# Third cross attention: probabilities and keys transposed by transfers within SBUF instead of by TensorE

## What was changed

Probabilities are no longer transposed by TensorE. ScalarE writes their high halves and VectorE their low halves in SBUF, untransposed, and two transposing transfers per unit, issued on SyncE's queue, write them transposed (two buffers). Keys are no longer transposed either: the halves of the normed rows, made by GpSimd in blocks by feature chunk, are transposed by four transfers per sample. The latents stand in the last block of rows, put there by a transfer, so that they need no products of their own; the last context row, the 1665th key, is still transposed by TensorE. The score buffer is single where it was double. VectorE applies the rows' norm with scale and offset, in two operations per tile of 256; before, it applied the norm alone and GpSimd scale and offset (but for the first sample).

```diff
+                def turn_keys(b):
+                    if b >= 2:
+                        sp.wait_ge(scores_made, R * (b - 1))
+                    for half, (to, made) in enumerate(((kh, rows_high), (kl, rows_low))):
+                        sp.wait_ge(made, NP_ * (b + 1))
+                        for c in range(NC):
+                            sp.dma_start(to[:, b % 2, c, 0:ODD].rearrange("p (m n) -> p m n", n=P),
+                                         rows2[:, b % 2, half, c, :, :].rearrange("p m n -> p (m n)"), transpose=True).then_inc(keys_turned, 16)
+                def turn(u):
+                    sp.wait_ge(p_high, u + 1)
+                    if u >= 2:
+                        sp.wait_ge(sums_made, u - 1)
+                    sp.dma_start(pth[:, u % 2, :, :], ph[:], transpose=True).then_inc(high_turned, 16)
+                    sp.wait_ge(p_low, u + 1)
+                    sp.dma_start(ptl[:, u % 2, :, :], pl[:], transpose=True).then_inc(low_turned, 16)
...
 # TensorE, a unit
-                    turn(0)
-                    turn(1)
...
-                        scores(b + (r + 2) // R, (r + 2) % R, 0)
-                    for g in range(2, TG):
-                        turn(g)
...
+                    if u + 2 < U:
+                        scores(u + 2)
                     if u > 0:
                         turn_means(u - 1)
+                    for group, of in fills(b, r):
+                        prepare(group, of)
+                    pe.wait_ge(high_turned, 16 * (u + 1))
+                    pe.wait_ge(sums_copied, u)
                     for m in range(KT):
...
+                        nc.tensor.matmul(PS[:, ACC, :], pth[:, u % 2, m, :], rows2[:, b % 2, :, :, m, :], start=(m == 0), stop=False)
+                    pe.wait_ge(low_turned, 16 * (u + 1))
+                    for m in range(KT):
+                        last = nc.tensor.matmul(PS[:, ACC, 0:D], ptl[:, u % 2, m, :], rows2[:, b % 2, 0, :, m, :], start=False,
                                                 stop=(m == KT - 1))
...
 # ScalarE
+                def high(u):
+                    act.wait_ge(exp_done, u + 1)
+                    if u > 0:
+                        act.wait_ge(high_turned, 16 * u)
+                    nc.scalar.activation(ph[:], sc[:, 0:ODD], ACT.Copy).then_inc(p_high, 1)
...
 # VectorE
+                def low(n):
+                    dve.wait_ge(p_high, n + 1)
+                    if n > 0:
+                        dve.wait_ge(low_turned, 16 * n)
+                    v.tensor_tensor(pl[:], sc[:, 0:ODD], ph[:], ALU.subtract).then_inc(p_low, 1)
+                def unit(b, r):
+                    u = b * R + r
+                    if u > 0:
+                        make_means(u - 1)
+                    if u + 2 < U:
+                        score(u + 2)
+                    for group, of in fills(b, r):
+                        prepare(group, of)
+                    beside(b, r)
+                    if u + 2 < U:
+                        weigh(u + 2)
+                        low(u + 2)
```

More of the change, by code:

```diff
@@ L1389, in inverse, with weigh @@
         rsqrt(self.k.nc, link, norm.rstd[:], norm.var[:], norm.tmp[:])
-    def first(self, dve, link, parts):
+    def weigh(self, dve, link, b, j):
         v, norm, vec = self.k.nc.vector, self.norm, self.vec
         dve.wait_ge(self.vec_loaded, 32)
[L1395 to L1406, removed]
+        at = lambda t: self.rows[:, b % 2, t, :]
+        m = self.parts[j]
+        odd = [KT] if m[-1] == KT - 1 else []
+        for t in list(m) + odd:
+            last = v.scalar_tensor_tensor(at(t), at(t), norm.mv[:, t, 0:1], vec["g1"][:], ALU.subtract, ALU.mult)
+        link(last)
+        for t in odd:
+            v.scalar_tensor_tensor(self.last_row[:, b % 2, :], at(t), norm.rstd[:, t:t + 1], vec["b1"][:], ALU.mult,
+                                   ALU.add).then_inc(self.last_made, 1)
+        for t in m:
+            last = v.scalar_tensor_tensor(at(t), at(t), norm.rstd[:, t:t + 1], vec["b1"][:], ALU.mult, ALU.add)
+        last.then_inc(self.rows_made, 1)
 def layer_1_ffn(k):
@@ L1479, in _ @@
                 k.l2x_rows.inverse(link)
-                k.l2x_rows.first(dve, link, range(4))
+                for j in range(4):
+                    k.l2x_rows.weigh(dve, link, 0, j)
                 st.wait(dve, "projected")
@@ L3503, in layer_2_xattn @@
-    POST_BANK = T_BANK + 1
+    cols = column_groups(KEYS)
+    PREP, POST_BANK, ACC = (4, 6), 5, 7
     VALUES_AT = 7
-    NT1 = KT + 1
-    FIRST_BANKS = 6
-    LAT_BANK, Q_BANK, EARLY = 6, 2, 4
+    LAT_BANK, Q_BANK = 0, 2
     X_ = lambda r: ("X", r, 0)
-    K_ = lambda c, j: ("K", c, j)
     Q_ = lambda c, j: ("Q", c, j)
[L3512 to L3518, removed]
@@ L3528, in layer_2_xattn @@
-    made_as = {(0, g): i for i, g in enumerate(opening)}
-    made_as[1, X_(0)] = G
+    ODD_KEY = ("O", 0, 0)
+    opening = [(ODD_KEY, 0), (Q_(0, 0), 0), (Q_(1, 0), 0)]
+    early = [[(X_(0), 1), (X_(1), 1)], [(X_(2), 1), (X_(3), 1)]]
+    first_fills = {0: [(X_(4), 1), (Q_(0, 1), 0)], 1: [(Q_(1, 1), 0), (X_(5), 1)], 2: [(X_(6), 1), (X_(7), 1)], 3: [(Q_(0, 0), 1)],
+                   4: [(Q_(1, 0), 1), (ODD_KEY, 1)], 5: [(Q_(0, 1), 1)], 6: [(Q_(1, 1), 1)]}
+    later_fills = {2: [Q_(0, 0)], 3: [Q_(1, 0)], 4: [ODD_KEY], 5: [Q_(0, 1)], 6: [Q_(1, 1)]}
@@ L3530, in layer_2_xattn, with fills @@
+    def fills(b, r):
+        if b == 0:
+            return first_fills.get(r, [])
+        return [(g, b + 1) for g in later_fills.get(r, [])] if b + 1 < B else []
+    made_as = {(b, g): i for i, (g, b) in enumerate(opening + early[0] + early[1])}
     for b_ in range(B - 1):
         for r_ in range(R):
-            for place_ in range(3):
-                for g_, of_ in fills(b_, r_, place_):
-                    made_as[of_, g_] = len(made_as)
+            for g_, of_ in fills(b_, r_):
+                made_as[of_, g_] = len(made_as)
@@ L3536, in ready @@
     def ready(b, r):
-        groups = [
-            g for g in opening + late_queries if (g[0] == "Q" and g[2] == r // HALF_R) or (g[0] == "K" and r == 0)]
+        groups = [Q_(c, r // HALF_R) for c in range(NC)] + ([ODD_KEY] if r == 0 else [])
         return 1 + max(made_as[b, g] for g in groups)
[L3542 to L3546, removed]
@@ L3555, in layer_2_xattn @@
+    rows_high, rows_low, tokens_put, keys_turned = (k.sem(f"l2x_{s}") for s in ("rows_high", "rows_low", "tokens_put", "keys_turned"))
     q_blocks = k.sem("l2x_q_blocks")
@@ L3578, in layer_2_xattn @@
         qtl = sb("qtl", [P, NC, R, P], F16)
[L3579 to L3582, removed]
+        rows2 = sb("rows2", [P, 2, 2, NC, KT, P], F16)
+        mask8 = sb("mask8", [P, KEYS], U8)
         bias = sb("bias", [P, KEYS])
[L3584 to L3587, removed]
+        sc = sb("sc", [P, KEYS])
+        gb = [sc[:, j * D:(j + 1) * D] for j in range(2)]
         rmax = sb("rmax", [P, 2])
         shift = sb("shift", [P, 2])
[L3590 to L3594, removed]
+        rsum = sb("rsum", [P, 4])
+        inv = sb("inv", [P, 4])
+        last_p = sb("last_p", [P, 4])
         last_mean = sb("last_mean", [P, D])
@@ L3598, in layer_2_xattn @@
         tick = sb("tick", [1, 1])
[L3599 removed]
+        x_ticks = sb("x_ticks", [1, R])
+        one = sb("one", [P, KT])
         norm = Norm(k, c_, "l2x_norm")
[L3601 removed]
         for layer in ("l1x", "l1a", "l1f"):
@@ L3618, in _ @@
                 sp.dma_start(wkT[:], chunked(ins["L2_xattn_Wk_t"])).then_inc(loaded["k"], 16)
+                sp.wait_ge(mask_set, 1)
                 load_mask(0)
+                sp.wait_ge(tokens_low, 1)
+                put_tokens(0)
+                turn_keys(0)
                 for to, n in ((wv, "Wv"), (wo, "Wout")):
                     sp.dma_start(to[:], chunked(ins["L2_xattn_" + n])).then_inc(loaded["rest"], 16)
[L3622 to L3629, removed]
+                turn(0)
+                turn(1)
+                for b in range(B):
+                    for r in range(R):
+                        u = b * R + r
+                        if b + 1 < B and r == 1:
+                            sp.wait_ge(bias_made, b + 1)
+                            load_mask(b + 1)
+                            put_tokens(b + 1)
+                            if 0 < b:
+                                sp.wait_ge(prep_made, made_as[b, ODD_KEY] + 1)
+                                sp.wait_ge(rows_low, NP_ * (b + 1))
+                                sp.wait_ge(last_made, b + 1)
+                        if b + 2 < B and r == 1:
+                            src.load(sp, b + 2)
+                        if b + 1 < B and r == 4:
+                            turn_keys(b + 1)
+                        if u + 2 < U:
+                            turn(u + 2)
             @block.gpsimd
@@ L3653, in split_high @@
-                def split_high(b):
+                    p = S if j == NP_ - 1 else P
+                    at = slice(m[0], m[-1] + 1)
```

(128 more changed lines are left out.)

405 lines of the change are left out of this document (118 added, 287 removed).

## The program it belongs to

```python
def _L2_xattn_ref(x, latents, mask, g1, b1, g2, b2, Wq, Wkv, Wout):
    ...
    xn = layer_norm(x, g1, b1)
    ln_lat = layer_norm(latents, g2, b2)
    q = ln_lat @ Wq
    kv = jnp.concatenate([xn, ln_lat], axis=1) @ Wkv
    k, v = jnp.split(kv, 2, axis=-1)
    ...
    weight = jnp.einsum('bhld,bhnd->bhln', q * scale, k * scale)
    ...
    weight = jnp.where(full_mask[:, None, None, :], weight, neg)
    weight = jax.nn.softmax(weight.astype(jnp.float32), axis=-1).astype(q.dtype)
    out = jnp.einsum('bhln,bhnd->bhld', weight, v)
    out = out.transpose(0, 2, 1, 3).reshape(b, l, heads * dim_head)
    return out @ Wout
```

## Baseline

| | before |
|---|---|
| median of 3 runs | 2842.51 us (2841.0 to 2850.33) |
| the profiled execution's own time | 2840.28 us |
| its span | 2838.6 us |
| TensorE matmul busy in the span | 2480.7 us (87%) |
| VectorE busy | 1703.8 us (60%) |
| ScalarE busy | 1222.1 us (43%) |
| GpSimd busy | 972.3 us (34%) |
| first and last score reduction of the third cross attention (line 4018) start at | 985.6 and 1725.9 us |

### Profiler output for the unedited kernel

One profiled execution on the slowest core, in us unless ns is written; L12 is line 12 of the kernel. 1 busy time (PEld: TensorE's weight loads), 2 busy tenths in 40 slices (PEclk: granted clock), 3 DMA queues, 4 the chain that ended last, 5 costly groups with the idle time before them and its releaser, 6 DMA issues. The chain is left out here.

```text
span 2838.6 us, 47491 instructions
## 1 busy us (share of the span) xinstructions
PE 2480.7 (87%) x18782; PEld 1608.8 (57%) x18829; DVE 1703.8 (60%) x3457; ACT 1222.1 (43%) x2196; POOL 972.3 (34%) x565
## 2 busy tenths in 40 slices
PE   8855889999988799999999998379979989988898
PEld 6733556666634456666666665145546655555555
DVE  6976265555384766666666652755575455553577
ACT  3333334444431244455545552334435544443344
POOL 6510224223042241334223400038744345332176
PEclk9977999999989999999999999789999999999999
DMA  4103332322140300100000000013322222220122
GB/s 116 51 1 121 92 97 85 99 69 71 29 150 0 113 1 29 29 1 29 29 29 4 1 1 1 30 61 100 119 59 65 71 59 77 59 58 20 45 85 69
DMA packets 85948, 157.78 MB, mean 56 GB/s; under 512 B 17385, under 2 KB 53954, under 8 KB 85730
## 3 DMA queue, kind: packets, MB, share of 16 engines
q1 hardware_dynamic: 82658, 146.36, 18.0%
q0 software_dynamic: 3072, 8.39, 1.0%
HBM read 114.74 MB, written 0.52 MB: 41 GB/s over the span
## 5 line engine op out<-in xcount | busy, mean ns | idle before, releaser
L3809 PE MATMUL PS<-l2x_rows,l2x_pth 128*128 128x512 f16 x832 | 281.0, 383 | 0.0
L98 PE MATMUL PS<-hot 128*128 128x512 f16 x533 | 155.4, 433 | 130.8 <-DVE l2a_t L2353 48.3
L4071 DVE TENSOR_TENSOR l2x_ptl<-PS,l2x_pth 128x512 f16<-128x512 f32 (+1 forms) x256 | 139.1, 585 | 208.9 <-ACT l2x_pth L3909 208.9
L3810 PE MATMUL PS<-l2x_rows,l2x_ptl 128*128 128x256 f16 x832 | 228.6, 275 | 0.0
L3643 POOL TENSOR_TENSOR l2x_rows<-l2x_rows,l2x_g 128x1024 f32<-128x1024 f32 (+1 forms) x28 | 58.6, 2094 | 419.2 <-DVE l2x_rows L4006 418.6
L3297 ACT ACTIVATE l3x_pT<-PS 128x512 f32<-128x512 f32 (+1 forms) x208 | 122.0, 592 | 153.3 <-PE PS L3137 150.8
L3426 DVE CUSTOM_DVE_ANT_0 l1x_junk<-PS,l1x_bias 128x1024 bf16<-128x1024 f32 (+1 forms) x128 | 123.1, 991 | 92.0 <-PE PS L3091 91.1
L98 PEld LDWEIGHTS PS<-hot 128*128 128x128 f16 x533 | 53.4, 109 | 213.6 <-DVE l2a_t L2353 49.2
L3909 ACT ACTIVATE l2x_pth<-PS 128x512 f16<-128x512 f32 (+1 forms) x256 | 117.9, 512 | 119.8 <-PE PS L3776 118.4
L3426 DVE CUSTOM_DVE_ANT_0 l3x_junk<-PS,l3x_bias 128x1024 bf16<-128x1024 f32 (+1 forms) x128 | 123.7, 990 | 43.3 <-PE PS L3091 41.9
L3739 PE MATMUL PS<-l2x_kh,l2x_qth 128*128 128x512 f16 (+1 forms) x512 | 130.1, 336 | 8.4 <-DVE l2x_qtl L3993 7.8
(11 more groups left out here) (867 smaller groups left out, 6585.9 us busy)
## 6 DMA issues: line engine op xcount, KB each, us to landing
l2f_unit<-in_L_ffn_units_dram SPq DMA_DIRECT2D x36, 384.0 KB, 3.0
l3f_unit<-in_L_ffn_units_dram SPq DMA_DIRECT2D x34, 384.0 KB, 3.1
l1x_kst<-l1x_kh SPq DMA_DIRECT2D x128, 100.1 KB, 2.2
l3x_kst<-l3x_kh SPq DMA_DIRECT2D x128, 100.1 KB, 2.2
l2x_rows<-in_ctx_dram SPq DMA_DIRECT2D x8, 1536.0 KB
l1x_ctx<-in_ctx_t_dram SPq DMA_DIRECT2D x7, 1601.0 KB, 7.8
l3x_ctx<-in_ctx_t_dram SPq DMA_DIRECT2D x7, 1601.0 KB, 6.4
l1x_kst<-l1x_kl SPq DMA_DIRECT2D x64, 100.1 KB, 2.2
```

The source lines that it names most:

```text
L98: self.nc.tensor.matmul(self.PS[:, bank, :], self.hot[:, 0:P], self.hot[:], start=True, stop=True)
L3809: nc.tensor.matmul(PS[:, ACC, :], pth[:, m, :], rows2[:, b % 2, m, :, :], start=(m == 0), stop=False)
L3810: last = nc.tensor.matmul(PS[:, ACC, 0:D], ptl[:, m, :], rows2[:, b % 2, m, 0, :], start=False, stop=(m == KT - 1))
L4071: v.tensor_tensor(ptl[:, m[0]:m[0] + len(m), :], PS[:, T_BANK + g % 2, 0:len(m) * P].rearrange("p (m n) -> p m n", n=P), pth[:, m[0]:m[0] ...
```

## Forecast, written ahead of the run

TensorE was taken to bound the attention stage, 64 units of 11.75 us. From 2842.5 us, 120 us of removed transposes came off and 15 us for the opening were added: 2738 us, range 2705 to 2870 us.

## On the chip

The edit saved 4.2% of the run time.

| | before | after |
|---|---|---|
| median | 2841.76 us (2835.6 to 2850.33) | 2723.67 us (2720.26 to 2726.34) |
| ratio, 95% interval | | 0.9582 [0.9554, 0.961] |
| span of the profiled execution | 2838.6 us | 2718.5 us |
| first and last score reduction start at | 985.6 and 1725.9 us | 987.9 and 1613.6 us |
| from the end of the layer before to the first score reduction | 34.0 us | 43.9 us |

What follows compares the result with a forecast made beforehand.

Steps and rivals of the forecast that it cites:

- TensorE bounds the stage and loses 1.9 us per unit, 120 us: Attention stage, 64 units of 11.75 us: removing probability and key transposes (1.5 + 0.35 us) from TensorE leaves about 9.9 us.
- The transfers cost 2 to 3.5 us and fit under 3.9 us: SyncE's queue: 2.5 transposing transfers per unit, one after another, estimated 2 to 3.5 us each, fit 9.9 us if under 3.9.
- The loop over the single score buffer takes 8.2 us: Each unit: reduction 2.2, exponential 1.9, high half 1.7, low half 1.8 us, with handovers about 8.2, under 9.9.
- VectorE fills about 8.3 of 9.9 us: VectorE per unit: one long low-half subtraction replaces those in PSUM, row scaling is added; about 8.3 of 9.9 us busy.
- 15 us for a longer opening: Stage start: waiting for row splitting, token placement and four key transfers, with a longer first fill, was charged 15 us.

## Afterwards

### Why the prediction was right, and where its terms were off

The measured outcome, 2723.67 us against 2841.76 us, has this main cause: TensorE set the pace of the 64 units of this attention, and the change took transposes from it. In the kernel before it worked 93.62 of 94 us in the middle samples and 69.91 of 70 us in the last. Put back alone in the changed kernel, into PSUM columns that nobody reads, the 13 fp32 transposes of probabilities per unit cost 66 us, and 1.42 us per unit where TensorE is the only limit. The transposes of keys, 0.47 us per unit by the trace, account for some 23 us more in the six middle samples; no run isolates them. The first sample gave another 21 us, in which TensorE had also waited. The longer opening (10 us) and the shorter end (8 us) nearly cancel.

The chain by which ScalarE and VectorE drained transposed blocks from two PSUM banks was not what bound the kernel before, as TensorE was full. But it stood close behind: with 9 of the 13 transposes left out of the kernel before, that chain held it at 10.48 us per unit in the last sample, where the changed kernel takes 9.12, and the whole gained only 41 us.

**TensorE bounds the stage and loses 1.9 us per unit, 120 us.** The mechanism held, and the sum between first and last score reduction was 115 us. TensorE's own work in a middle unit fell by 11.59 - 9.61 = 1.98 us. But the gain was not uniform. The middle units lost 1.56 us, the last 1.52, those of the first sample 3.65. The step read one stretch at 11.75 us and took it for all 64; the middle mean was 11.59. That the sum came so near is partly luck, since two errors offset each other. TensorE's waits, 0.42 us per middle unit after, were left out. So was the first sample, where TensorE had waited 8.6 us for low halves and preparations between 985 and 1094 us before and waited for VectorE only once, 1.1 us, in the same window after. Of the first sample's 29 us, putting the 13 transposes back takes 8.5; the waits of 8.6 us and the transposes of keys, about 4 us, belong to the other 21, and the rest was not taken apart. With 9 of 13 transposes left out of the kernel before the first sample did not become shorter, at a granted clock of 0.93 instead of 0.98 in 985 to 1079 us, so what bound it is not shown.

**The transfers cost 2 to 3.5 us and fit under 3.9 us.** Too low for the latency: they land after 3.9 to 4.1 us at the median. Right for what counts, as they follow each other every 1.9 to 2.4 us on the queue. With the key transfers of six samples left out the kernel took 2731.82 us (ratio to before 0.9593, the changed kernel 0.9582), so these set nothing. With the high halves transferred twice it took 2783.0 us, 56 us more, in the units where row loads or key transfers stand in front: the margin there is less than one transfer. Behind row loads the queue may already cost some 3 us in all, an estimate from the distances that no run isolates.

**The loop over the single score buffer takes 8.2 us.** With TensorE relieved of the low halves' product the units of the last sample ran at 8.28 us. The number was near, but by luck: the passes over the buffer took 7.35 us with their handovers, where the estimate had 8.2, and the other 0.93 us are VectorE's two operations for the means, which the estimate did not have in the loop.

**VectorE fills about 8.3 of 9.9 us.** As a mean, near: 80.98 of 94 us is 8.6 of 10.0. As a bound, wrong, and this is the step that missed. Two things were missing: that the row scaling is not spread over the units, and that the low halves' subtraction is slowed by GpSimd. VectorE's timeline of the kernel after, in one unit that scales rows:

```profile
1237.72 1.89 DVE L3927 CUSTOM_DVE_ANT_0 l2x_sc<-PS,l2x_bias 128x1665 f32<-128x1665 f32 x1 [1.66 <-issue]
...
1239.72 1.66 DVE L1399 SCALAR_TENSOR_TENSOR l2x_rows<-l2x_rows,l2x_row_norm_mean_var,l2x_g 128x256 f32<-128x256 f32 x4
1241.42 1.67 DVE L1405 SCALAR_TENSOR_TENSOR l2x_rows<-l2x_rows,l2x_row_norm_rstd,l2x_b 128x256 f32<-128x256 f32 x4
1243.01 0.16 DVE L3936 RECIPROCAL l2x_inv<-l2x_rsum 128x1 f32<-128x1 f32 x1
1243.27 3.61 DVE L3942 TENSOR_TENSOR l2x_pl<-l2x_sc,l2x_ph 128x1664 f16<-128x1664 f32 x1
1246.80 0.47 DVE L3948 SCALAR_TENSOR_TENSOR l2x_mean<-PS,l2x_inv,l2x_last_mean 128x256 f32<-128x256 f32 x1
1247.30 0.48 DVE L3949 SCALAR_TENSOR_TENSOR l2x_mean<-PS,l2x_inv,l2x_mean 128x256 f32<-128x256 f32 x1
1247.71 1.89 DVE L3927 CUSTOM_DVE_ANT_0 l2x_sc<-PS,l2x_bias 128x1665 f32<-128x1665 f32 x1
```

From one score reduction to the next, 10.0 us, VectorE is never idle: reduction, eight row operations, the low halves at twice their length, the means. In such units, three in each sample from 1 to 6, it is VectorE that sets the pace. Without the low halves' product, which takes 1.4 us from TensorE, these three kept their 9.93 to 10.06 us, and the kernel gained only 33 us. With the scaling moved back to how it was before, two of the three fell to 9.12 us, but the next two took 10.4 and 10.9, and the kernel took 2725.9 us: nothing gained.

**15 us for a longer opening.** The mechanism held and the size was near: from the end of the layer before to the first score reduction it took 43.9 instead of 34.0 us, so 10 us, and 43.6 to 44.2 us in five variants of the changed kernel. TensorE waits there for the key transfers, as foreseen:

```profile
PE PS L3723 <- DMA l2x_kl<-l2x_rows: 4.1, 1, 4.1
```

The forecast was 14 us too high, and no single term explains it. The opening was charged 5 us too much; the sum had no term for the end, which became 8 us shorter; the stage in between fell 5 us short of its 120; and in the traces the layers ahead, which are unchanged, ended 7.6 us earlier by scatter. Why the end became shorter was not taken apart.

### What to carry to other kernels

When a bounding engine is relieved, list each helper engine's work unit by unit, not as a mean over a sample: here a mean of 8.6 of 10 us hid units in which VectorE was full, and TensorE waited 15.9 us for it. Look for the limit that stands next: work that passes through two PSUM banks and two more engines left one at 10.48 us per unit, so leaving out 9 of 13 transposes gained 41 us where the whole change gained 118. For a queue of transfers, what has to fit into a unit is the distance of successive ones, not the time to landing, and the crowded units are those to check. Measure a stage's opening from the end of the layer before it: counted from the start of the program, 10 us looked like 2.

### What the runs showed of the hardware

GpSimd and VectorE block each other in whole instructions. GpSimd's timeline of the kernel after, beside the unit shown above:

```profile
1243.23 1.89 POOL L3667 TENSOR_TENSOR l2x_rows<-l2x_rows,l2x_one 128x1024 f16<-128x1024 f32 x1 [47.97 <-DVE l2x_rows L1405]
1245.20 3.66 POOL L3672 TENSOR_TENSOR l2x_rows<-l2x_rows 128x1024 f16<-128x1024 f32 x1
```

The multiplication starts at 1243.23 us and takes its usual 1.89 us. VectorE's subtraction of two SBUF operands starts 0.04 us later and takes 3.61 us, which is about the rest of GpSimd's instruction plus its own 1.89 us. GpSimd's next instruction then takes 3.66 us instead of the 2.11 to 2.14 us that it takes undisturbed, as it starts while VectorE's is still under way. Where VectorE starts first, GpSimd pays. In the first sample:

```profile
1009.72 1.87 DVE L3942 TENSOR_TENSOR l2x_pl<-l2x_sc,l2x_ph 128x1664 f16<-128x1664 f32 x1
...
1009.80 3.54 POOL L3667 TENSOR_TENSOR l2x_rows<-l2x_rows,l2x_one 128x1024 f16<-128x1024 f32 x1 [49.68 <-DVE l2x_rows L1405]
```

The Trainium skill, "SBUF — State Buffer", section SBUF: two separate sides, describes it as an exclusive lock on the shared port pair, held for the whole instruction by whichever of the two starts first, when VectorE's operation has two SBUF inputs and GpSimd's reads SBUF. The trace agrees: in all 18 units where GpSimd's long multiplication started up to 0.1 us ahead, VectorE's subtraction took 3.54 to 3.61 us, and in the three where VectorE's was ahead by 0.1 us, GpSimd's took 3.54 us.

Transposing transfers of 426 KB in 2-byte elements moved 177 GB/s while the DMA engines were busy, landed after 3.9 us and could follow each other every 2.0 us on one queue. Behind the load of a sample's rows such a transfer took 4.45 to 5.19 us to issue, and landed after 7.0 to 9.4 us. An fp32 transpose of 128 by 128 costs TensorE 0.109 us of issue, though its row shows 273 ns.
